# Gated rows of a feed-forward in an SBUF ring, two groups of transposes behind an output product, and an addition at a slot's head

### Which function is being tuned?

```python
def _swiglu(h):
    a, b = jnp.split(h, 2, axis=-1)
    return jax.nn.silu(a) * b
hs = jnp.einsum('bsd,ndf->nbsf', x, sw1) + sb1[:, None, None, :]
shared_out = jnp.einsum('nbsf,nfd->bsd', _swiglu(hs), sw2) + sb2.sum(0)
probs = jax.nn.softmax(x @ gate_w + gate_b, axis=-1)
topk_probs, topk_idx = jax.lax.top_k(probs, TOP_K)            # TOP_K = 2 of 8 experts
cw = jnp.sum(jax.nn.one_hot(topk_idx, N_EXPERTS, dtype=x.dtype) * topk_probs[..., None], axis=2)
hr = jnp.einsum('bsd,edf->ebsf', x, rw1) + rb1[:, None, None, :]
out_e = jnp.einsum('ebsf,efd->ebsd', _swiglu(hr), rw2) + rb2[:, None, None, :]
routed_out = jnp.einsum('ebsd,bse->bsd', out_e, cw)
return shared_out + routed_out
```

### What does the change do?

The gating of a routed expert writes its result to `gm`, a new ring of two tiles in SBUF, in place of writing it back into the bank of `b`; the weighing reads `gm` (and, as before, the expert's shares `cwB` in SBUF). A hidden product into the bank of `b` waits for the gating two slots before it in place of the weighing. On TensorE, in slot 3 the transposes of the shares and of the normed rows are issued behind the slot's output product in place of ahead of it. On VectorE, the addition into `X` is issued at the head of slot 2, in place of behind the operation that makes the negative mean times the scale (`e_rows_3`).

```diff
--- before.py
+++ after.py
@@ -204,6 +204,7 @@
         gl = kl[:].rearrange("p (o n) -> p o n", o=2)
         cwB = part(0, [2, NE, GT])
         fxn = sb("fxn", [P, G4, D])
+        gm = sb("gm", [P, 2, GT])
         fxf = xTf[:, 0:GT]
         sil = part(0, [2, GT])
         gw = part(0, [3, GT])
@@ -257,6 +258,13 @@
             if p < 0:
                 g, p, par = g - 1, p + NX, 1 - par
             return g, p, par, (par * NX + p) % 2
+
+        def gate_free(eng, g, p):
+
+            if p == 2:
+                eng.wait_ge(s["f_w"], g * NX + 1)
+            else:
+                reached(eng, s["f_g"], g * NE + p - 2 if p > 2 else (g - 1) * NE + p + NX - 2)
 
         def follow(b, t, par):
 
@@ -660,10 +668,7 @@
                 g, p, par, o = slot_ahead(g, p, par, 3)
                 i = g * NX + p
                 act.wait_ge(s["f_h"], i + 1)
-                if p == 2:
-                    act.wait_ge(s["f_w"], i - 1)
-                else:
-                    reached(act, s["f_g"], g * NE + p - 2 if p > 2 else (g - 1) * NE + p + NX - 2)
+                gate_free(act, g, p)
                 act.activation(sil[:, o, :], PS[:, 2 * o, :], ACT.Silu,
                                bias=b1[:, ORD[p], 0:1]).then_inc(s["f_s"], 1)
 
@@ -999,7 +1004,10 @@
                     pe.wait_ge(s["f_xh"], g + 1)
                     pe.wait_ge(s["f_xl"], g + 1)
                 for j in range(2):
-                    reached(pe, s["f_w" if j else "f_s"], g * NX + p - 1)
+                    if j == 0:
+                        reached(pe, s["f_s"], g * NX + p - 1)
+                    else:
+                        gate_free(pe, g, p)
                     w = slice(j * F, (j + 1) * F)
                     m = mm3(pe, PS[:, 2 * o + j, :], w1h[:, e, w], w1l[:, e, w], fxh[:, par, :], fxl[:, par, :])
                 m.then_inc(s["f_h"], 1)
@@ -1032,13 +1040,13 @@
                         beside(g - (NG - 4), p)
                     if p == 1 and not first:
                         e_back(g - 1, True)
+                    if p == 5 and n_after > 1:
+                        e_gate(g + 2)
+                    e_output(g, p, par)
                     if p == 3 and n_after > 0:
                         e_gate_t(g + 1, 1 - par)
                     if p == 3 and n_after > 1:
                         e_rows_t(g + 2)
-                    if p == 5 and n_after > 1:
-                        e_gate(g + 2)
-                    e_output(g, p, par)
                 if n_after == 0 and beside is None:
                     e_back(g, False)
 
@@ -1519,8 +1527,12 @@
                 dve.wait_ge(s["f_s"], i + 1)
                 if p == 0:
                     reached(dve, s["f_lo"], i - 2)
+                elif p < 3:
+                    reached(dve, s["f_w"], i - 2)
+                else:
+                    reached(dve, s["f_w"], i - 1)
                 h = PS[:, 2 * o + 1, :]
-                m = dve.scalar_tensor_tensor(gw[:, 0, :] if p == 0 else h, h, b1[:, ORD[p], 1:2], sil[:, o, :],
+                m = dve.scalar_tensor_tensor(gw[:, 0, :] if p == 0 else gm[:, p % 2, :], h, b1[:, ORD[p], 1:2], sil[:, o, :],
                                              ALU.add, ALU.mult)
                 m.then_inc(s["f_g"] if p > 0 else s["f_w"], 1)
 
@@ -1535,7 +1547,7 @@
                 dve.wait_ge(broadcast_in(par, e), 16 * (turn + 1 + k * NG // 2))
                 dve.wait_ge(s["f_g"], g * NE + p)
                 reached(dve, s["f_lo"], i - 2)
-                dve.tensor_tensor(gw[:, p % 3, :], PS[:, 2 * o + 1, :], cwB[:, par, e, :],
+                dve.tensor_tensor(gw[:, p % 3, :], gm[:, p % 2, :], cwB[:, par, e, :],
                                   ALU.mult).then_inc(s["f_w"], 1)
 
             def e_add(k, g):
@@ -1560,6 +1572,8 @@
                         steps[1] = min(steps[1] + n, CUT)
 
                 for p in range(NX):
+                    if p == 2 and not first:
+                        e_add(k, g - 1)
                     chain(2)
                     if p >= 6:
                         next_chain(2)
@@ -1567,8 +1581,6 @@
                         e_rows_2(g + 2)
                     if p == 2 and n_after > 1:
                         e_rows_3(g + 2)
-                    if p == 2 and not first:
-                        e_add(k, g - 1)
                     if p + 3 < NX or n_after > 0:
                         e_multiply(g, p, par)
                     chain(2)
```

### Where does the old version spend its time?

The page is one execution under the profiler, slowest core; times in us unless marked ns, Lnnn a source line. Parts: engine busy times, 40 slices in busy tenths (PEclk is TensorE's granted clock), DMA queues, the critical chain, the costliest instruction groups (busy, mean ns, idle before and its releaser), DMA issues. The chain is left out here.

```text
span 1544.0 us, 28374 instructions
## 1 busy us (share of the span) xinstructions
PE 1438.5 (93%) x7836; PEld 1189.0 (77%) x7836; DVE 1129.5 (73%) x3201; ACT 901.5 (58%) x1773; POOL 752.7 (49%) x802
## 2 busy tenths in 40 slices
PE   4999999999999999998999999999998999999998
PEld 3888888886777777766888778788876777777776
DVE  5677777777777777876786676767776777777775
ACT  3555555566666666675555455455435666666665
POOL 1220000025666666754544544545565666666665
PEclk9999999999999999999999999999999999999999
DMA  5000000012331331231101101101102233233232
GB/s 164 13 1 0 0 0 0 0 37 82 103 110 60 104 110 60 105 110 56 56 2 56 56 1 55 55 1 56 56 1 97 83 118 112 80 116 113 79 117 76
DMA packets 42267, 96.49 MB, mean 62 GB/s; under 512 B 4499, under 2 KB 24394, under 8 KB 41162
## 3 DMA queue, kind: packets, MB, share of 16 engines
q1 hardware_dynamic: 37964, 92.95, 17.3%
q10 hardware_dynamic: 4222, 2.60, 0.6%
HBM read 90.68 MB, written 4.85 MB: 62 GB/s over the span
## 5 line engine op out<-in xcount | busy, mean ns | idle before, releaser
L384 POOL TENSOR_TENSOR kl<-AF,kh 128x512 fp32r<-128x512 f32 x288 | 370.7, 1288 | 230.5 <-ACT kh L676 230.5
L1523 DVE SCALAR_TENSOR_TENSOR PS<-PS,b1n,AF 128x512 f32<-128x512 f32 x256 | 193.9, 758 | 114.5 <-ACT AF L667 110.7
L288 PE MATMUL PS<-AR,w1h 128*128 128x512 f32 x576 | 234.8, 408 | 18.6 <-DVE AF L1538 17.1
L667 ACT ACTIVATE AF<-PS,b1n 128x512 f32<-128x512 f32 x288 | 197.2, 685 | 90.8 <-PE PS L290 90.7
L290 PE MATMUL PS<-AR,w1l 128*128 128x512 f32 x576 | 227.5, 395 | 0.0
L289 PE MATMUL PS<-AR,w1h 128*128 128x512 f32 x576 | 227.0, 394 | 0.0
L676 ACT ACTIVATE kh<-AF 128x512 fp32r<-128x512 f32 x288 | 181.3, 629 | 58.9 <-PE PS L290 46.1
L1538 DVE TENSOR_TENSOR AF<-PS,AF 128x512 f32<-128x512 f32 x256 | 176.9, 691 | 10.8
L288 PEld LDWEIGHTS PS<-AR,w1h 128*128 128x128 f32 x576 | 108.2, 188 | 69.0 <-DVE AF L1538 43.5
L1212 PE MATMUL PS<-wt,AF 128*128 128x256 f32 x512 | 132.5, 405 | 0.0
L290 PEld LDWEIGHTS PS<-AR,w1l 128*128 128x128 f32 x576 | 108.4, 188 | 25.6
(11 more groups left out here) (273 smaller groups left out, 3132.6 us busy)
## 6 DMA issues: line engine op xcount, KB each, us to landing
AF<-cw_rows SPq DMA_DIRECT2D x128, 512.0 KB, 5.4
AF<-decay_rows SPq DMA_DIRECT2D x8, 2048.0 KB, 7.1
X<-in_L_attn_a_Q_dram SPq DMA_DIRECT2D x8, 512.0 KB, 4.1
out_dram<-X SPq DMA_DIRECT2D x16, 256.0 KB, 2.3
AF<-in_L_ffn_rw_dram ACTq DMA_DIRECT2D x1, 1024.0 KB
AF<-in_L_ffn_rw_dram ACTq DMA_DIRECT2D x1, 512.0 KB
cw_rows<-cwT SPq DMA_DIRECT2D x32, 16.0 KB
AF<-in_L_attn_b_W_in_dram ACTq DMA_DIRECT2D x1, 384.0 KB
```

The source lines that it names most:

```text
L288: pe.matmul(dst, ah, bh, start=start, stop=False)
L384: pool.tensor_tensor(gl[:, o, :], gw[:, p % 3, :], fp(gh[:, o, :]), ALU.subtract).then_inc(s["f_lo"], 1)
L667: act.activation(sil[:, o, :], PS[:, 2 * o, :], ACT.Silu, bias=b1[:, ORD[p], 0:1]).then_inc(s["f_s"], 1)
L1523: m = dve.scalar_tensor_tensor(gw[:, 0, :] if p == 0 else h, h, b1[:, ORD[p], 1:2], sil[:, o, :], ALU.add, ALU.mult)
```

### How fast was the old version?

| What | Value |
|---|---|
| median of three runs | 1545.93 us |
| the profiled execution, its own time | 1545.83 us |
| its span in the profile | 1544.0 us |
| TensorE matmul busy | 1438.5 us (93%) |
| VectorE busy | 1129.5 us (73%) |
| ScalarE busy | 901.5 us (58%) |
| GpSimd busy | 752.7 us (49%) |
| remainder on GpSimd (L384), 288 times | 370.7 us, 1288 ns each |
| gating on VectorE (L1523), bank to bank, 256 times | 193.9 us, 758 ns each |
| weighing on VectorE (L1538), 256 times | 176.9 us, 691 ns each |
| granted TensorE clock, 1160 to 1500 us | 1.00 |

### Faster or slower?

New time over old: 1.0981, so slower.

The kernel with the change took 1697.49 us (median of four runs, 1694.25 to 1700.4) against 1545.16 us for the kernel before on the same chip: a ratio of 1.0981, with a 95% interval of 1.0958 to 1.1003. That is 152.3 us slower, where 29 us was forecast; the range, which ended at 1606 us, does not hold it.

What follows compares the result with a forecast made beforehand. The prediction took TensorE to bound both feed-forwards and summed 1546 us before, less 10 us gained, plus 39 us of weighing waits reaching the path, to 1575 us, with a range of 1534 to 1606 us.

Steps and rivals of the forecast that it cites:

- The main cause: On VectorE, a weighing with two SBUF inputs waits until GpSimd is done; the remainder holds GpSimd 1.29 us in nearly every slot.
- The wait of one weighing: Weighing on VectorE: meeting a GpSimd remainder two times in three, at a random moment, it waits 0.4 us on average.
- the 110 us that were forecast: Waits of 256 weighings for GpSimd's remainder, added to VectorE's time: about 110 us.
- The share that reaches the end: About a third of VectorE's added waits reaches the path, through late mean operations and gatings TensorE waits for: 39 us.
- The gain: TensorE's stalls in both feed-forwards, for the weighing and the addition: at most about 27 us to win, put at 10 us.
- the normed rows 0.6 us later: With the addition ahead of the mean operation, normed rows, their transposes and the silu come about 0.6 us later per group.
- The earlier release of the bank: Releasing the bank after the gating frees it 0.7 us sooner for hidden products, whose waits for the weighing total 17.1 us.

### Why was the prediction right in direction and wrong in size?

**The main cause, rightly named.** With both inputs in SBUF the weighing has to wait for GpSimd's long operations: with the gated rows in the SBUF ring it took 1506 ns on average in place of 691, which is 208.7 us more of VectorE over 256 weighings. With the ring alone, the two moves undone, the kernel took 1676.85 us against 1544.68 before; with the two moves alone (transposes behind the output product, addition at the slot's head) 1550.47; with the whole change and GpSimd's remainder cut to 16 of 512 columns 1530.80, against 1525.28 for the kernel before with the same cut, and the median weighing fell back to 693 ns. The prediction had read this from the mean operation of the statistics (it makes the negative mean times the scale for the layer norm), which reads two SBUF tiles of four elements and took 734 ns as a rule and 153 ns at the shortest, and in the group shown ended just when GpSimd did. That reading held.

The Trainium skill ("SBUF — State Buffer", section "Who interferes with whom") says that a DVE instruction with two SBUF inputs contends with a GpSimd instruction that reads SBUF, that this is an exclusive lock, and that the order of issue decides who blocks. The trace agrees in two places: a weighing that started 0.05 us ahead of a remainder took 0.69 us and the remainder 1.79 us, and one that started 0.23 us behind a remainder took 1.62 us. It does not in a third, where a weighing stood for 3.49 us: two GpSimd operations that started after it went ahead of it.

**The wait of one weighing: forecast 0.4 us, measured 0.815 us (1506 less 691 ns).** The step that failed is the estimate that a weighing meets a remainder two times in three at a random moment of it. Both factors were too small: 213 of the 256 weighings waited (83%), and these waited 0.98 us on average, not half a remainder (0.65 us). A weighing does not meet GpSimd at a random moment: some start right after a remainder has started, as the one 0.23 us behind, and 20 stood 3.4 us or more, for several GpSimd operations in a row, which makes 56 of the 208.7 us. A cautious price was at hand in the rows: a whole remainder, 1.29 us, for each of 256 weighings is 330 us; the measured 208.7 us lie between that and the 110 us that were forecast.

**The share that reaches the end: forecast a third, measured about three quarters.** 152.3 of 208.7 us came through (73%); with the ring alone 132.2 of 184.1 us (72%). The step that failed is the path: the forecast let a third of the waits through, by late mean operations and gatings alone. That third was taken from no row; it could hold only if VectorE's idle time took up the rest. VectorE worked 142.4 us of 185.1 us in eight steady groups (groups that follow each other at an even pace) of the kernel before; after, it is busy 24.6 us of a group of 28.4. Its queue is in program order, so that a weighing that stands also holds the next gating, for which the hidden products now wait (41.2 us with the shared rows), and the routing chain, the statistics and the addition. And the weighing is itself a link of a path that the forecast did not name: weighing, rounded copy, remainder, output product. The rounded copy waited 226.5 us for the weighing (10.0 before), the output products 49.1 us for the remainder (4.8 before). A steady group took 28.25 us in place of 23.14.

**The gain: forecast 10 us, measured none.** The step that failed is to count waits of TensorE as time to be won. With the two moves alone the share transposes waited no more for the addition (10.2 us before), but the hidden products waited 6.1 us longer for the weighing and 6.8 us anew for the silu, and a steady group took 23.15 us against 23.14. With the ring alone the share transposes waited 50.8 us for the addition; the moves took that to 5.3 us, and the kernel became 20.6 us slower. By the timelines what sets the group is a chain on the other engines: weighing, mean operation, normed rows on ScalarE, the silu in order behind them, gating, weighing, and the hidden product that waits for it. The moves do not shorten it: from the first weighing to the hidden product it took 5.47 us against 5.45. Where GpSimd's remainder was cut in the kernel before, the mean operation took 0.58 us less and a steady group 0.60 us less. The forecast that the addition ahead of the mean operation makes the normed rows 0.6 us later was wrong as well: they started 1.59 us after the weighing's start against 1.56 before, since the mean operation of the kernel before stood waiting for GpSimd for about as long as the addition takes (0.58 against 0.68 us). The earlier release of the bank does shorten a wait: with GpSimd's remainder cut, the hidden products waited 3.9 us for the gating and 7.5 us for the silu with the change, against 17.1 us for the weighing without it. Yet the kernel with the change was 5.5 us behind, 22.64 us per steady group against 22.54. There no wait of the mean operation is left for the addition to hide in, and the weight loads of the normed rows' transposes wait for ScalarE 16.9 us in place of 8.7; but 35 us of the weighings' waits were left in that run as well, and which of these takes the gain back was not tried.

**What stays open.** The ring alone (132.2 us) and the two moves alone (5.8 us) add up to 138.0 us, 14.3 us less than the whole change. With the two moves the weighing's mean rose further, from 1410 to 1506 ns, 24.6 us in all (385.6 less 361.0). That is about what the longest weighings added: 20 took 3.4 us or more with the whole change and 10 with the ring alone, 27.9 us of waiting more. Which of the two moves brings them there was not tried. Nor was the ring without the moves and without the collision, so that whether the earlier release alone wins anything is open.

### What carries over to other kernels?

Before an operand of VectorE moves from PSUM to SBUF, count its SBUF inputs: with two, the operation may have to take its turn with GpSimd, as here, and the price is read from any such operation already in the trace, by its shortest against its median time and by whether it ends when GpSimd's does. Do not price the wait by half a GpSimd operation at a random moment where the two engines are in step through semaphores: here 83% of the operations waited, for 0.98 us where one GpSimd operation takes 1.29, and most of the wait reached the end. Count the operations that stand in GpSimd's queue behind the first, too. A wait of the busiest engine is a gain only if what it waits for comes sooner: follow the chain on the other engines first.

### What did the runs show that was not expected?

A VectorE operation that waits for GpSimd can be passed over: in the timeline of one group a weighing of 3.49 us started while a remainder ran, and ended only 0.55 us after a further remainder and a third operation, which GpSimd ran one right behind the other. Of the 256 weighings 20 took as long. In the same stretch another weighing, of 1.84 us, got in between two GpSimd operations in a row, and the second of these took 1.78 us, about 0.5 us longer than its usual 1.29. So GpSimd operations in a row sometimes keep VectorE out until the last of them, up to 3.5 us here, and sometimes not; what decides it was not tried.

The kernel before already paid for the collision in 28 of its 32 mean operations of four elements, at some 0.58 us each (734 ns less the 151 ns of the median with the remainder cut to 16 columns). In the kernel with the two moves alone, where the addition of 0.68 us stands between the weighing and the mean operation, its median is 156 ns, and the normed rows came as late as before.
